# A projection inside a causal attention: its eight pieces issued in one iteration or spread over several

**Profiler page.** One profiled execution on the slowest core, in us unless ns is written; L12 is line 12 of the kernel. 1 busy time (PEld: TensorE's weight loads), 2 busy tenths in 40 slices (PEclk: granted clock), 3 DMA queues, 4 the chain that ended last, 5 costly groups with the idle time before them and its releaser, 6 DMA issues.

```text
span 1201.9 us, 22438 instructions; the slowest of 8 cores (1190.9 to 1201.9 us)
## 1 busy us (share of the span) xinstructions
PE 1119.8 (93%) x8816; PEld 512.6 (43%) x8838; DVE 706.6 (59%) x999; ACT 603.4 (50%) x815; POOL 119.4 (10%) x186
## 2 busy tenths in 40 slices
PE   3998998999888877999999999999999999999998
PEld 1443443444434433444444444444444444444443
DVE  2368787687777734688874544544544544543343
ACT  3336687888787887244443334334333333332400
POOL 2011134123231330000000000000000000000000
PEclk9999899999999999999999999999999999999999
DMA  9999989967999885567784453444443433332572
GB/s 280 314 330 330 273 284 336 321 232 227 308 312 304 255 296 159 186 187 213 221 200 111 97 123 97 97 123 97 99 121 97 102 92 97 77 99 71 119 145 78
DMA packets 152983, 225.56 MB, mean 188 GB/s; under 512 B 108144, under 2 KB 112368, under 8 KB 137520
## 3 DMA queue, kind: packets, MB, share of 16 engines
q1 hardware_dynamic: 149040, 214.28, 61.3%
q0 software_dynamic: 3840, 9.84, 2.8%
HBM read 148.19 MB, written 46.53 MB: 162 GB/s over the span
## 4 chain that ended last, share of the span: by engine, by line
PE 75%; DMA 9%; ACT 8%; POOL 4%; issue 2%; DVE 2%; SPq 0%; POOLq 0%; DVEq 0%
PE sc L775 37%; PE av L797 16%; ACT E L876 7%; PE pj L611 6%; PE pj L729 5%; PE av L704 4%; PE sc L657 4%; PE sc L797 2%; DMA ring<-wqk 2%; DMA ring<-wg 2%; DMA ring<-wv 2%; POOL E L1232 2%; POOL swp L1213 2%; PE su L704 2%; DMA ring<-wu 1%
## 5 line engine op out<-in xcount | busy, mean ns | idle before, releaser
L876 ACT ACTIVATE E<-sc 128x1024 bf16<-128x1024 f32 (+1 forms) x288 | 264.6, 979 | 50.8 <-PE sc L657 50.7
L899 ACT ACTIVATE sg<-sc,st 128x512 bf16<-128x512 f32 x128 | 87.8, 686 | 331.1 <-PE sc L775 331.0
L775 PE MATMUL sc<-TU,xqT 128*128 128x512 fp8e4 x1024 | 241.9, 379 | 0.0
L775 PE MATMUL sc<-TG,xqT 128*128 128x512 fp8e4 x1024 | 241.9, 379 | 0.0
L797 PE MATMUL av<-TD,hqT 128*128 128x512 fp8e4 x896 | 195.7, 379 | 0.0
L1121 DVE TENSOR_TENSOR h<-sc,sg 128x512 f32<-128x512 f32 x128 | 88.4, 691 | 162.5 <-PE sc L775 153.8
L611 PE MATMUL pj<-xT,wqk 128*64 128x512 bf16 (+1 forms) x928 | 133.0, 398 | 21.4 <-DVE xT L964 20.9
L775 PEld LDWEIGHTS sc<-TU,xqT 128*128 128x128 bf16 x1024 | 100.2, 98 | 120.8
L775 PEld LDWEIGHTS sc<-TG,xqT 128*128 128x128 bf16 x1024 | 100.2, 98 | 120.8
L797 PEld LDWEIGHTS av<-TD,hqT 128*128 128x128 bf16 x896 | 87.7, 98 | 105.7
L704 PE MATMUL av<-E,V 128*32 128x256 bf16 (+2 forms) x2432 | 100.0, 274 | 22.1 <-POOL E L1232 14.3
(11 more groups left out here) (88 smaller groups left out, 872.1 us busy)
## 6 DMA issues: line engine op xcount, KB each, us to landing
ring<-wg SPq DMA_DIRECT2D x28, 1024.0 KB, 17.0
ring<-wu SPq DMA_DIRECT2D x28, 1024.0 KB, 12.3
ring<-wd SPq DMA_DIRECT2D x16, 1024.0 KB, 11.7
dstg<-wd SPq DMA_DIRECT2D x16, 1024.0 KB, 6.6
hqs<-hq SPq DMA_DIRECT2D x64, 256.0 KB, 3.0
ring<-wqk SPq DMA_DIRECT2D x8, 1024.0 KB, 13.5
ring<-xu SPq DMA_DIRECT2D x8, 1024.0 KB, 25.5
swp<-QK POOLq DMA_DIRECT2D x64, 128.0 KB, 8.6
```

The source lines that it names most:

```text
L775: ins = e.matmul(bank[n % 2], xqT[t % 2][:, kc, :], W[:, n, kc * 512:(kc + 1) * 512], start=(kc == 0), stop=(kc == 7))
L876: on(e.activation(E[s % NE][:, :, a:z], SC[s % 2][:, :, a:z], AF.Exp, bias=-CSTAB, scale=0.125), s_sc, s + 1).then_inc(s_exp, 1)
L899: on(e.activation(sg[n % 2], G[n % 2], AF.Silu, scale=col(t, 19)), s_g, i + 1).then_inc(s_sg, 1)
```

**Timings so far.**

| what | before |
|---|---|
| time, median of 3 runs | 1204.69 us (1199.13 to 1207.01) |
| the profiled execution's own time | 1203.49 us |
| its span, slowest core | 1201.9 us |
| TensorE busy in the span | 1119.8 us (93%) |
| ScalarE busy in the span | 603.4 us (50%) |
| TensorE, ScalarE busy from 160 to 460 us | 263.3 us, 248.5 us of 300 |

**Reference program.**

```python
qkv = x @ w_qkv                       # x: 2048 x 1024 per core
q, k, v = split into 16 heads of 64
q, k = apply_rope(q), apply_rope(k)
scores = einsum('bhqd,bhkd->bhqk', q, k) * dh ** -0.5, causal
out = softmax(scores) @ v
x = layernorm(x + out @ w_out)
gate = silu(bitlinear(x, w_gate)); up = bitlinear(x, w_up)
x = layernorm(x + bitlinear(gate * up, w_down))
```

**Change tried.** The condition under which a fill is handed out gets a second value: where a group has not been begun, the share must have reached 8. Within a group, 1 is still enough.

```diff
         if s < NSTEP:
             share += 5.4 if c == 0 else 3.56
-            while done_f < NFILL and share >= 1:
+            while done_f < NFILL and share >= (1 if done_f % 8 else 8):
                 share -= 1
                 done_f += 1
                 if done_f % 32 == 0:
                     rope(1 + (done_f - 1) // 64, 1 if done_f % 64 == 32 else 0)
                 if done_f % 8 == 0:
                     break
```

**Effect.** Run time went up by 1.8%.

The changed kernel takes 1224.8 us (median of 4 runs, 1224.21 to 1227.17) against 1204.63 us: ratio 1.0177, 95% interval 1.0149 to 1.0204, slower by 20 us. In some executions of the experiments the cores of one die ran at a lower clock; the comparisons leave those out, so for the experiments the ratios count, not bare medians.

A forecast was written before the change was run, and what follows sets the result against it. TensorE and ScalarE were taken as nearly balanced in the attention, neither able to run far ahead. Lumps costing 44 x 0.9 plus 6 x 0.9, 45 us, were cut to 35; the forecast was 1238 us, range 1214 to 1254.

The forecast's parts named there:

- ScalarE's hole: In the attention, ScalarE's 0.76 us gap in the group shown was to grow to over 1 us.
- nothing given back in the feed-forward: What follows the attention runs at full TensorE use, so it was to recover none of the loss.
- The cost of a lump: In the attention, eight pieces issued in one iteration were to start the next scores about 0.9 us later.
- one smooth group: The group shown, 5.04 us for two iterations in the kernel before, from which the cost per group was worked out.
- holes of the loop that absorb the lumps: Strongest way to end not slower: existing holes absorb the lumps and fewer switches save 5 us, giving 1200 us.
- the sum of 45: Attention groups: 44 x 0.9 plus 6 x 0.9 is 45 us, then taken as 35 us.
- Diagonal steps should blunt this: Diagonal steps in the attention, with shorter exponentials and mask waits of their own, were to lessen the 45 us.
- half of the twelve lumps: In the denser first head pair, half of its twelve groups were to suffer: 6 x 0.9 us.
- The switch of about 0.1 us: Attention iterations without pieces were each to save a switch of about 0.1 us.

**Why the prediction was right, and too large.**

**The main cause.** The loop is the 99 iterations that hand out the pieces of the projection. Issued in lumps of eight, the pieces leave 55 of them empty. In those TensorE has about 1.35 us of work against 1.96 us of exponentials and waits, because the next scores may not start before the exponential of two steps back; in the 44 full ones the next scores stand behind 1.92 us of pieces, and ScalarE runs dry. The traces put all of the changed kernel's waits for exponentials, 48.4 us a core, in iterations whose predecessor had no pieces. Means over the eight cores, in the loop of 257.9 us before and 282.1 us after:

| TensorE in the loop | before | after | difference |
|---|---|---|---|
| waits for exponentials | 3.7 us | 48.4 us | +44.7 |
| waits for nothing the profile shows | 9.1 us | 1.0 us | -8.1 |
| waits for the mask | 9.5 us | 2.3 us | -7.2 |
| busy | 233.6 us | 228.7 us | -4.9 |
| the loop | 257.9 us | 282.1 us | +24.2 |

Three kernels tried this, all with plain copies in place of the transposing transfers of the feed-forward. Handing pieces out in lumps of four, which leaves 11 iterations empty instead of 55, took 0.9973 of the time of the kernel before, so nothing was lost. Halving the exponentials of both kernels took the waits for exponentials of the changed one to 0.9 us and most of the loss out of the eleven groups of two iterations without a diagonal step (0.19 us a group instead of 0.70, medians). Still 10 us of loss stayed in that pair, where full exponentials had 17: its waits for the mask rose from 9.6 to 20.3 us, and 16.8 us of these again follow an iteration without pieces. So in both pairs the lost time stands behind empty iterations, with full exponentials as waits for them and with halved ones as waits for the mask. The clock isn't it: half-clock stretches were 7.2 us a core in the loop before and 3.4 after.

**Direction and place: right.** The forecast was 1238 us, within 1214 to 1254; measured were 1224.8 us. It had the attention loop longer by the two engines waiting in turn, ScalarE's hole grown from 0.76 to over 1 us (1.36 measured), and nothing given back in the feed-forward; the loop grew by 22.8 us in the median core and the feed-forward took 715.7 us both times.

**Size: the forecast was +33 us (its sum took 35), the measured +20 us.** Three terms were off.

- *The cost of a lump, forecast at 0.9 us (its own working gives 337.75 - 336.91 = 0.84), is 0.70 us* in plain groups of two iterations (4.92 to 5.62 us, medians). The forecast took the end of the first pair of exponentials, 2.85 us after the scores begin, from the kernel before, where ScalarE was still behind with older work. After a lump it is idle and starts at once: the exponentials end about 2.5 us after. The cycle was forecast at 5.9 us and is 5.62.
- *The kernel before was taken to run at the pace of one smooth group.* That group took 5.04 us; the mean of the plain ones is 5.36 us, since stalls of up to 2 us and waits for the mask fall into them. The changed kernel has most of these no longer, or has them inside waits that it pays anyway. This gave back 15 us (the second and third line of the table). The prediction had named holes of the loop that absorb the lumps only as the way to end not slower, and had no term for them; the 10 us taken off the sum of 45 had other reasons. The 44.7 us of waits lie close to that sum, which had 40 of its 45 us in these 44 groups, but it was a sum of longer cycles, so the match is partly luck. Over all 44 groups the loop lost 24.2 us, 0.55 us each.
- *"Diagonal steps should blunt this": false.* The 33 groups with diagonal steps lost 21 of the 24 us (0.59 us a group of two iterations, 0.74 of three, means), the 11 plain ones 3 us in the mean. And head pair 0, where half of the twelve lumps were to cost 0.9 us, got 2.3 us shorter: TensorE's waits for VectorE there fell from 7.1 to 1.7 us, more than its waits for exponentials rose (1.2 to 5.6 us).

The switch of about 0.1 us, said to be saved in iterations without pieces, points the right way: TensorE's busy time fell by 4.9 us. No run isolates it, and up to 1.9 us of the fall is an estimate of what the clock did, half of the 3.8 us of half-clock stretches that went. The Trainium skill (TensorEngine Tiling (Array Packing), Key Properties) says that a change of tiling mode drains TensorE; the traces agree in kind, with a gap of 0.41 us between weight loads where the scores follow the pieces in the kernel before and after alike.

**The longest wait wasn't the cause.** ScalarE's 69 us for the pieces, in 44 waits at the projection's copy, read as if the copy blocked the exponentials. With the copy put behind the first exponential the changed kernel got slower still, 1.0433 times the kernel before against 1.0151, and its plain cycle went from 5.62 to 5.95 us. The copy stood in a gap that waits for scores anyway and cost at most 0.17 us of a lump in a plain cycle. The Trainium skill (PSUM — Partial Sum Buffer, Engine vs sequencer instructions) has ScalarE's queue as strict FIFO; the trace agrees: the second exponential came behind the copy although its scores had long been there.

**What stays open.** That the stalls with no releaser vanish because TensorE waits for exponentials anyway is argued from the traces and wasn't tried by itself. Nor was the mask wait, which falls with full exponentials and rises with halved ones. And no kernel had lumps of eight without empty iterations, or empty iterations without lumps of eight: the two weren't varied one without the other.

**What to carry to other kernels.**

Where two engines feed each other through two buffers, filler work for one is worth most where it stands: give every iteration enough to cover the difference between the engines (here 1.96 - 1.35 us, about three pieces of 0.22 us), and count the iterations that get none. When the cost of a change is summed from a cycle, take the mean of many cycles of the kernel before and not one smooth cycle, and let the idle engine start at once in the cycle after. Before moving what an engine waits for longest, check what that engine could do in its place: if it has nothing, the wait is the symptom.

**What the runs showed of the hardware.**

TensorE stalls for up to 2.2 us with no semaphore to wait for, at the same matmul on several cores: matmul number 4221, of the row sums, stalled 2.2, 1.9 and 1.9 us on cores 1, 2 and 7. On the profiled core of the kernel before, from the timeline of TensorE:

```profile
380.12 0.38 PE L704 MATMUL su<-E,onesb 128*32 128x256 bf16 x5
382.66 0.40 PE L704 MATMUL su<-E,onesb 128*32 128x256 bf16 x3 [2.15 <-issue]
```

And its DMA queues from 379.9 to 382.9 us (packets, MB, share):

```profile
q1 hardware_dynamic: 143, 1.04, 93.7%
q0 software_dynamic: 21, 0.03, 4.2%
q8 instruction: 1, 0.02, 2.5%
```

One transfer of the instruction queue falls into the stall; the trace has it start at 380.1 us, and the whole kernel has 73 of them with 1.20 MB, 16 KB each. The Trainium skill (Runtime: NRT & Kernel Launch, Instruction fetch mechanics) says that an engine's instructions are refilled in blocks of 16 KiB and that crossing a block costs little, mostly hidden. The size agrees. The cost doesn't in a dense stretch of short matmuls: these waits are 9.1 us of the 257.9 us of the loop before, and 1.0 us after the change, where TensorE has other waits in every cycle. Two things in the traces speak for the refill. The 73 stalls of the eight cores before stand at only 18 places, and these lie multiples of about 122 matmuls apart (3123, 3245, 3367, 3488), which with as many weight loads is some 244 instructions; and 72 of the 73 begin at most 2.5 us after the start of one of the 30 such transfers that each core has in the loop, one in 8.6 us. After the change the 30 transfers are still there, but only 10 stalls. That the refill is what the stall waits for is still inferred from time and position; no run changed it.
